# Routing columns moved out of the first walk of a graph kernel, with more buffers in the second and third

**Profiler page.** One profiled execution on the slowest core, in us unless ns is written; L12 is line 12 of the kernel. 1 busy time (PEld: TensorE's weight loads), 2 busy tenths in 40 slices (PEclk: granted clock), 3 DMA queues, 4 the chain that ended last, 5 costly groups with the idle time before them and its releaser, 6 DMA issues. The chain is left out here.

```text
span 13907.9 us, 287709 instructions
## 1 busy us (share of the span) xinstructions
PE 9797.8 (70%) x54289; PEld 6373.7 (46%) x54290; DVE 8762.4 (63%) x35577; ACT 4355.2 (31%) x15647; POOL 8589.9 (62%) x8833
## 2 busy tenths in 40 slices
PE   4556666666666666667777773677777578888887
PEld 4433333343333333344444442555555356666666
DVE  5566666664444444465555556777777667777777
ACT  0011001023333333332222221333333246666653
POOL 0067777755666666627777771677777447777750
PEclk9766666669999999979999995889989668888889
DMA  0132222222222222212222221222222334444430
GB/s 21 52 83 77 76 76 77 76 76 68 64 64 64 64 64 64 64 37 53 53 53 53 53 53 29 51 54 54 54 54 54 38 89 107 108 107 108 108 83 18
DMA packets 622431, 903.90 MB, mean 65 GB/s; under 512 B 309405, under 2 KB 448957, under 8 KB 622132
## 3 DMA queue, kind: packets, MB, share of 16 engines
q0 software_dynamic: 367040, 816.32, 23.5%
q1 hardware_dynamic: 255348, 87.11, 2.5%
HBM read 845.50 MB, written 59.83 MB: 65 GB/s over the span
## 5 line engine op out<-in xcount | busy, mean ns | idle before, releaser
L1169 POOL DMA_INDIRECT conv_got<-rows_conv,conv_record x3520 | 3459.4, 983 | 1814.4 <-issue 994.3
L1371 DVE TENSOR_TENSOR sums<-sums,bank 128x128 f32 (+3 forms) x8800 | 2769.2, 315 | 1413.2 <-PE bank L1256 1131.5
L1209 PE MATMUL bank<-sums 128*128 128x512 f16 x14064 | 3375.4, 363 | 0.0
L1310 DVE TENSOR_SCALAR sums<-sums 128x1760 f16<-128x1760 f16 x1758 | 1200.4, 683 | 2216.4 <-PE bank L1209 2211.7
L1256 PE MATMUL bank<-conv_got,conv_hot 128*128 128x128 bf16 (+1 forms) x10560 | 1341.4, 244 | 1601.8 <-DVE conv_hot L1321 1143.8
L1169 POOL DMA_INDIRECT cos_got<-rows_cos,cos_record x1760 | 1667.0, 947 | 813.7 <-issue 499.9
L1169 POOL DMA_INDIRECT msg_got<-rows_msg,msg_record x1760 | 1723.9, 979 | 683.9 <-issue 524.1
L1169 POOL DMA_INDIRECT gat_got<-rows_gat,gat_record x1760 | 1677.3, 953 | 543.1 <-issue 428.9
L1256 PEld LDWEIGHTS bank<-conv_got,conv_hot 128*128 128x128 bf16 x10560 | 801.9, 105 | 2328.1 <-DVE conv_hot L1321 1397.3
L1397 ACT ACTIVATE sums<-sums 128x128 f16<-128x128 f32 x1758 | 706.3, 402 | 3535.4 <-PE bank L1209 3507.0
L1209 PEld LDWEIGHTS bank<-sums 128*128 128x128 f16 x14064 | 1275.9, 101 | 953.5 <-issue 118.5
(11 more groups left out here) (330 smaller groups left out, 15392.0 us busy)
## 6 DMA issues: line engine op xcount, KB each, us to landing
conv_got<-rows_conv,conv_record POOLq DMA_INDIRECT x3520
msg_got<-rows_msg,msg_record POOLq DMA_INDIRECT x1760
cos_got<-rows_cos,cos_record POOLq DMA_INDIRECT x1760
gat_got<-rows_gat,gat_record POOLq DMA_INDIRECT x1760
rows_gat<-gat_rows_rows SPq DMA_DIRECT2D x98, 130.0 KB, 2.1
rows_conv<-first_part SPq DMA_DIRECT2D x14, 672.0 KB, 4.4
conv_record<-records_dst SPq DMA_DIRECT2D x440, 16.0 KB
rows_cos<-cos_rows_rows SPq DMA_DIRECT2D x98, 65.0 KB, 1.9
```

The costliest lines, as they stand in the source:

```text
L1169: pool.indirect_dma_start(out=got[:, s, 0:width], out_offset=None, in_=rows, in_offset=bass.IndirectOffsetOnAxis(ap=record[s // HU][:, s % ...
L1209: ins = pe.matmul(bank[RB + q][:, 0:size], lane[:, k % 2, :], tile_hot[:, k % 2, a:a + size], start=False, stop=True, skip_group_check=True)
L1310: dve.tensor_scalar(tile_hot[:, k % 2, :], space["tiles_h"][:, :], tile_of[:, bass.ds(first_column + n, 1)], None, ALU.is_equal).then_inc( ...
L1371: dve.tensor_tensor(row, row, bank[banks[s % len(banks)]][:, 0:row.shape[-1]].unsqueeze(1), ALU.add).then_inc(added.handle, 1)
```

**Old kernel.**

| | us |
|---|---|
| median of 3 runs | 13925.76 |
| the runs | 13908.6 to 13926.77 |
| the profiled execution's own time | 13910.05 |
| its span in the profile | 13907.9 |

**Task.**

```python
h = _graph_conv(x, s, d, W1, b1, norm_src, norm_dst)     # first walk: h[s] summed by d, also counts degrees
...
h = _graph_conv(h, s, d, W2, b2, norm_src, norm_dst)     # second walk
...
msgs = edge_weight[:, None] * h[edge_src]
agg = jax.ops.segment_sum(msgs, edge_dst, num_segments=N_NODES)    # third walk
...
out = jax.ops.segment_sum(h_src * attn[:, None], tgt, num_segments=num_nodes)   # fourth walk, summed by src
...
rst = jax.ops.segment_sum(msg, dst, num_segments=N_NODES)          # fifth walk
```

**Modification.** The first walk no longer routes. The second walk routes nine columns a turn into three buffers, the third seven into four, and TensorE's routing stage has no lag any more. In the first walk one comparison makes the one-hots of eight tiles, with float32 operands, one of them an iota copied into a PSUM bank; the comparison that prepares the ranking reads the same iota. Each engine that adds in the first two walks loads sixteen block numbers at once where it loaded eight. The clearing of the routing banks moves to the second walk.

```diff
-ROUTED = {"conv1": (2, 0, True), "conv2": (8, 2 * (T - 1), False), "msg": (6, 2 * (T - 1) + 8 * T, False)}
-ROUTE_LAG = {"conv1": 4, "conv2": 3, "msg": 3}
-ROUTE_AT = {"conv1": [4, 8], "conv2": [2 * j for j in range(8)], "msg": [0, 2, 5, 8, 10, 13]}
+ROUTED = {"conv2": (9, 0, [0, 1, 2] * 3), "msg": (7, 9 * T, [0, 1, 2, 0, 1, 2, 3])}
+ROUTE_AT = {"conv2": [0, 2, 4, 5, 7, 9, 11, 13, 14], "msg": [0, 2, 5, 7, 9, 12, 14]}
...
+    iota_far = bank[3][:, 0:P]
...
+            def slot_free(t, c, k):
+                back = next(d for d in range(1, per_turn + 1) if slot_of[(k - d) % per_turn] == slot_of[k])
+                return route_column(t, c, k) - back + 1
...
-                if c % HU == 0:
-                    eng.load(regs, block_row[0:1, bass.ds(t * U + c, HU)])
-                return eng.snap(regs[c % HU], min_val=0, max_val=NB - 1)
+                if c % len(regs) == 0:
+                    eng.load(regs, block_row[0:1, bass.ds(t * U + c, len(regs))])
+                return eng.snap(regs[c % len(regs)], min_val=0, max_val=NB - 1)
...
-                                ins = pe.matmul(bank[RB + q][:, 0:size], lane[:, k % 2, :], tile_hot[:, k % 2, a:a + size], start=False, stop=True,
+                                ins = pe.matmul(bank[RB + q][:, 0:size], lane[:, slot_of[k], :], tile_hots[slot_of[k]][:, a:a + size], start=False, stop=True,
...
-                    routing = [(route, route_lag)] if routes else []
+                    routing = [(route, 0)] if routes else []
...
-                                              iota_h[:, 0:NB].unsqueeze(1).to_broadcast([P, RC, NB]), ALU.is_equal).then_inc(rank_hot_set.handle, 1)
+                                              iota_far[:, 0:NB].unsqueeze(1).to_broadcast([P, RC, NB]), ALU.is_equal).then_inc(rank_hot_set.handle, 1)
...
-                                if late or not first or k >= 2:
-                                    if not (late and k < 2):
-                                        dve.wait_ge(routed.handle, routed.at(n - 1))
-                                    else:
-                                        dve.wait_ge(routed.handle, routed.at(route_column(t, c, 0)))
-                                dve.tensor_scalar(tile_hot[:, k % 2, :], space["tiles_h"][:, :], tile_of[:, bass.ds(first_column + n, 1)], None,
+                                if not first or slot_used(k):
+                                    dve.wait_ge(routed.handle, routed.at(slot_free(t, c, k)))
+                                dve.tensor_scalar(tile_hots[slot_of[k]], space["tiles_h"][:, :], tile_of[:, bass.ds(first_column + n, 1)], None,
...
+                        if ranks:
+                            if s % HU == 0:
+                                here = record[s // HU][:, :, 1:2].bitcast(F32).to_broadcast([P, HU, P])
+                                dve.tensor_tensor(hot[:, s:s + HU, :], here, iota_far.unsqueeze(1).to_broadcast([P, HU, P]),
+                                                  ALU.is_equal).then_inc(hot_set.handle, 1)
+                            return
```

More of the change, by code:

```diff
@@ L74 @@
 assert ST * SU == EC and NT * 2 == NB
-assert 2 * (T - 1) + (8 + 6) * T >= EC and KT <= 1 << LOWBITS
+assert (9 + 7) * T >= EC and KT <= 1 << LOWBITS
 class Signal:
@@ L238, in edge_space @@
     take("tail", "tile_hot", KT, F16)
-    take("tail", "lane_far", 2 * P)
-    take("tail", "lane_hi", P, F16)
-    take("tail", "lane_lo", P, F16)
     take("tail", "hot_hi", RC * NB, BF16)
@@ L255, in edge_space @@
     space["hot_hi"] = space["hot_hi"].rearrange("p (g c b) -> p g c b", g=2, c=RC)
-    for name in ("lane_far", "lane_hi", "lane_lo"):
-        space[name] = space[name].rearrange("p (s l) -> p s l", s=2)
     return space
@@ L1054, in layers @@
     ones_set = signal("ones_set")
+    lists_clear = signal("lists_clear")
+    lists_begun = signal("lists_begun")
     rank_hot_set = signal("rank_hot_set")
@@ L1067, in layers @@
         space[k] for k in ("tile_of", "lane_of", "code_hi", "code_lo", "hi_src", "tile_hot", "hot_hi", "place"))
-    lane_far, lane_hi, lane_lo = (space[k] for k in ("lane_far", "lane_hi", "lane_lo"))
     prefix = bank[2][:, 0:NB]
+    iota_far = bank[3][:, 0:P]
     def walk(name, key, rows, width, kind):
@@ L1081, in walk @@
         if routes:
-            per_turn, first_column, late = ROUTED[name]
-            route_at, route_lag = ROUTE_AT[name], ROUTE_LAG[name]
+            per_turn, first_column, slot_of = ROUTED[name]
+            route_at = ROUTE_AT[name]
+            slots = max(slot_of) + 1
         with ExitStack() as scope:
@@ L1098, in walk, with hots, slot_used @@
                 leaky = sb(f"{name}_leaky", [P, 2, 4, HEADS], F32, scope)
+            if routes:
+                tile_hots = [tile_hot[:, k, :] for k in range(2)]
+                tile_hots += [sb(f"{name}_tile_hot{k}", [P, KT], F16, scope)[:, :] for k in range(2, slots)]
+                lane_far = sb(f"{name}_lane_far", [P, slots, P], F32, scope)
+                lane_hi = sb(f"{name}_lane_hi", [P, slots, P], F16, scope)
+                lane_lo = sb(f"{name}_lane_lo", [P, slots, P], F16, scope)
             acc = {"conv": sums_conv, "msg": sums_msg, "cos": sums_cos, "gat": sums_gat}[kind]
             list_v = records[key].rearrange("(p c) w -> p c w", c=KT)
+            def hots(t, c):
+                return t * 2 + c // HU + 1 if ranks else t * U + c + 1
             def route_column(t, c, k):
-                return (t + c // U - late) * per_turn + k
+                return (t + c // U) * per_turn + k
+            def slot_free(t, c, k):
+                back = next(d for d in range(1, per_turn + 1) if slot_of[(k - d) % per_turn] == slot_of[k])
+                return route_column(t, c, k) - back + 1
+            def slot_used(k):
+                return slot_of[k] in slot_of[:k]
             def route_steps(t, c, first):
                 s = c % U
-                if routes and not (first and late):
+                if routes:
                     for k, at in enumerate(route_at):
@@ L1148, in body @@
                             if not first:
-                                sp.wait_ge(hot_set.handle, hot_set.at(t * U + (h + 1) * HU - U))
+                                sp.wait_ge(hot_set.handle, hot_set.at(hots(t - 1, h * HU + HU - 1)))
                                 sp.sem_inc(waits_passed.handle, 1)
@@ L1181, in _ @@
                         pe.wait_ge(ones_set.handle, ones_set.at(1))
+                        pe.matmul(prefix, ones[0:NB, :], space["place_diag"][0:NB, :], start=True, stop=True, skip_group_check=True)
+                    if name == "conv2":
+                        pe.wait_ge(lists_clear.handle, 1)
                         for q in range(4):
-                            pe.matmul(bank[RB + q][:, :], lane_hi[:, 0, :], tile_hot[:, 0, 0:512], start=True, stop=True, skip_group_check=True)
-                        pe.matmul(prefix, ones[0:NB, :], space["place_diag"][0:NB, :], start=True, stop=True, skip_group_check=True)
+                            pe.matmul(bank[RB + q][:, :], lane_hi[:, 0, :], tile_hot[:, 0, 0:512], start=True, stop=True,
+                                      skip_group_check=True).then_inc(lists_begun.handle, 1)
                     def rank(t, c, first):
@@ L1240, in multiply @@
                         if kind in ("conv", "msg"):
-                            pe.wait_ge(hot_set.handle, hot_set.at(t * U + c + 1))
+                            pe.wait_ge(hot_set.handle, hot_set.at(hots(t, c)))
                             pe.wait_ge(gathered[s].handle, gathered[s].at(t * 16 + (c // U + 1) * 16))
@@ L1267, in _ @@
                 def _(dve):
-                    regs = [dve.alloc_register(f"{name}_dve_block{j}") for j in range(HU)]
+                    regs = [dve.alloc_register(f"{name}_dve_block{j}") for j in range(U if kind == "conv" else HU)]
                     if ranks:
                         dve.memset(got[:, :, width:], 1.0)
-                        dve.memset(tile_hot[:, :, :], 0.0)
-                        dve.memset(lane_hi[:, :, :], 0.0).then_inc(ones_set.handle, 1)
+                        dve.tensor_copy(iota_far, iota[:, :]).then_inc(ones_set.handle, 1)
+                        dve.wait_ge(ones_set.handle, ones_set.at(1))
+                    if name == "conv2":
+                        dve.memset(tile_hot[:, 0, :], 0.0)
+                        dve.memset(lane_hi[:, :, :], 0.0).then_inc(lists_clear.handle, 1)
+                        dve.wait_ge(lists_begun.handle, 4)
                     dve.wait_ge(blocks_in.handle, blocks_in.at(16))
@@ L1302, in set_tile_hot @@
                                 n = route_column(t, c, k)
-                                if ranks and k == 0:
-                                    dve.wait_ge(place_split.handle, place_split.at(t * 2))
-                                if late or not first or k >= 2:
-                                    if not (late and k < 2):
```

(23 more changed lines are left out.)

**Effect.** New time over old: 0.9726, so faster.

The changed kernel takes 13541.83 us (median of 4 runs, 13534.26 to 13544.54), the kernel before on the same chip 13925.15 us: a ratio of 0.9726, 95% interval 0.971 to 0.9743, or 383 us less. The profiled execution has a span of 13541.9 us.

A forecast was written before the change was run, and what follows sets the result against it. The prediction took GpSimd's gathers to bound the first and third walks and a ring through two routing buffers the second. Savings of 480 us (second walk) and 70 us (first) gave 13926 - 550 = 13375 us, between 13270 and 13530.

The forecast's parts named there:

- the ring of waits in the second walk: Second walk: two routing buffers make VectorE and TensorE wait on each other, 25.1 us a turn though gathers need 20.1.
- three slots (buffers) and no lag together: Second walk: with both, VectorE can compare ahead while TensorE multiplies; nine columns take TensorE 18.4 us, under GpSimd.
- I expect 20.7 us a turn, some collisions included: Second walk's turn after the change, 4.4 us shorter over 110 turns: 480 us less.
- The third walk gets a seventh column, still hidden: no change: Third walk: bound by GpSimd's gathers at 20.5 us a turn, so the added column costs nothing.
- The first walk: GpSimd-bound at 20.9 us a turn; fewer VectorE comparisons falling into gathers were to give 20.3, 70 us less.
- the gather of 1.67 us: First walk: a gather takes this long when VectorE's wide comparison falls into it; two such comparisons a turn go.
- the wide comparisons read PSUM: First walk: the two new wide comparisons read PSUM, part of the expected 20.3 us a turn; no separate size given.
- The way to the other side: Slower case, 14150 us: first walk loses 2 us a turn, second stays at 25.1; chance of slower 0.04.

**Why the prediction was wrong.**

The direction was right, and so was the reading of the ring of waits in the second walk, but 13375 us with an upper bound of 13530 stands against 13541.83 measured. What failed is the price of the collisions between VectorE's comparison of 1,760 columns and GpSimd's gathers, in the second and the third walk. Step by step:

**The second walk is bound by a ring of waits, not by an engine: right, and the main cause of the gain.** Before, the turn took 25.1 us although its gathers needed 20.1. Shown by the run that changed only the routing's lag from three tiles to none in the kernel before: turn 20.4 us, 13390 us against 13898, a ratio of 0.9635 (0.9619 to 0.9651). The prediction named three slots (buffers) and no lag together; no lag is enough, and so is the third slot. In the changed kernel with the lag put back the turn was 21.3 us, and with eight of the nine columns in two slots 21.1 us. In the ring TensorE finished an old column three tiles late, VectorE waited for that buffer, and the one-hot that TensorE needed next stood behind the wait. Reading the column sooner or having a spare buffer each shortens the wait: VectorE stood idle ahead of a comparison for 1.52 us in the mean of the second walk before, for 0.46 with the lag alone taken out of the kernel before, and for 0.85 with three slots and the old lag. The whole change takes it away altogether: none of the walk's 990 comparisons waited for TensorE.

**"I expect 20.7 us a turn, some collisions included": this is the term that failed.** It was 21.7 us. The prediction took 20.1 us from the old mean gather of 0.96 us and so left 0.6 us a turn for further collisions, without a row for that price; measured are 1.6. The price belongs not to the comparison but to the place where it falls. Before, the comparison waited for TensorE (874 of 876 in the second walk, 563 of 659 in the third, by more than 0.1 us), and 8 and 33 gathers of these walks took more than 1.2 us. Freed of that wait, it begins straight after an addition, often 0.1 to 0.25 us ahead of the next gather, and such a gather takes 1.25 to 1.40 us instead of 0.95: 445 and 349 gathers took more than 1.2 us. With the comparison cut to 128 columns and all else kept, both walks ran at 20.0 us a turn with gathers of 0.95 us, though TensorE was busier than ever (461 of 500 us). With the same work in another order, the comparison ahead of the addition, the ratio fell from 0.9726 to 0.9634 (0.9618 to 0.965), so it is the place and not the work.

**"The third walk gets a seventh column, still hidden: no change": wrong by 97 us, for the same reason.** The turn went from 20.5 to 21.4 us. The seventh column itself was nearly hidden: with all seven and the comparison ahead of the addition, the turn is 20.6 us. What was put at nothing is what comes of more slots and no lag in this walk: the wait is gone here too, for all of its 770 comparisons. Which of the two did it was not tested in this walk.

**The first walk: the time was nearly right, the reason mostly not, so that part is luck.** 20.3 us a turn was forecast, 20.0 measured, 33 us to the good. The prediction put the gather of 1.67 us down to the routing comparison that falls into it. An earlier line of VectorE's timeline of the kernel before shows another, the wide comparison that prepares the ranking:

```profile
2016.60 0.97 DVE L1281 TENSOR_TENSOR sums<-sums,iota_h 128x784 bf16<-128x784 bf16 x1
```

It begins 0.18 us ahead of that gather, and all 139 gathers of over 1.5 us in the first walk before have such a ranking comparison begun ahead of them. The kernel with nothing routed in the first walk, but all comparisons as before, kept gathers of 1.53 to 1.74 us and had a turn of 21.2 us. With the old 16-bit ranking comparison and the new comparison for eight tiles the turn is 20.0 us. So what made the gain is the one comparison for eight tiles, which moves the ranking comparison from just ahead of a gather to just behind the start of one. The other reason given, that the wide comparisons read PSUM, is worth about 0.3 us a turn: with the iota read from SBUF the turn is 20.3 us.

**The way to the other side** (TensorE at its lower clock, a stalled ranking) did not come: in the second walk the granted clock stayed at 1.00, the upper level. In the first it fell from a mean of 0.67 to 0.50, the lower level, when the routing's matmuls went, and the turn still became shorter: TensorE was busy for 273 of 500 us there and did not set it.

Of the two misses, (21.7 - 20.7) x 110 = 110 us and 97 us, less the 33 us gained in the first walk, the sum is 174 us; the miss was 167 us.

The Trainium skill, page "SBUF — State Buffer", section "🔬 SBUF: two separate sides", says that while VectorE runs an operation in one of its two-port modes, GpSimd cannot write the descriptors of its DMAs. The traces agree in effect: gathers of 1.30 instead of 0.95 us under the comparison of 1,760 columns. They show neither the port nor the mode of that comparison.

**What to carry to other kernels.**

When a wait is taken out, look up what the freed instruction will run beside. Here the wait had set the phase of a VectorE operation against the gathers, and a mean taken under the old waits was no price for the new phase: read single rows by their offset to each other, not the mean duration. And where several parts of a change aim at one ring, try the smallest one alone: here one number, the lag, brought 508 us (a ratio of 0.9635), and the change as a whole, with its extra buffers, 383 (0.9726).

**What the runs showed of the hardware.**

How long a gather takes follows from the offset between its start and that of the comparison. It is read from the ends of the lines in the timelines, 400 us of each walk named; a gather that meets no comparison takes 0.95 us.

- A comparison of 1,760 columns that begins 0.1 to 0.7 us ahead of the gather: the gather ends 0.81 to 0.84 us after the comparison does (242 gathers in the second and third walk after). So the gather was held, as an estimate from 0.13 us after its start, and then ran its remaining 0.82. Example: a comparison at 4014.82 takes 0.67 and ends at 4015.49, and the gather at 4014.97 takes 1.35 and ends at 4016.32, 0.83 later.
- One that begins less than 0.1 us ahead: nothing lost, 0.94 to 0.95 us (32 gathers in the same stretches). The step is sharp: gathers went up to 1.41 us at 0.1 us ahead, and took 0.95 at 0.09.
- One that begins between 0 and 0.16 us into the gather: 0.94 to 0.96 us, nothing lost (62 gathers in the second walk of the kernel before with the lag alone changed).
- One that begins 0.16 to 0.46 us into it: the gather ends 0.12 to 0.13 us after the comparison (97 gathers in that walk, 75 in the second walk with the comparison ahead of the addition). So it was held near its end, again as an estimate. Example: a comparison at 4011.00 takes 0.68 and ends at 4011.68, and the gather at 4010.64 takes 1.16 and ends at 4011.80.
- One that begins later than 0.5 us into it, with no other ahead of it: nothing lost again, 0.94 to 0.95 us (40 gathers in the second walk after).

The ranking comparison, which has two tensors as inputs, held a gather only at the first place: ahead of one it cost 0.6 to 0.8 us, while begun 0.02 to 0.16 us into one (26 gathers of the changed kernel with that comparison back in 16 bits) it ran on past the end of the gather, and the gather took 0.94 to 0.95 us. The eight-tile comparison shows what the place of one input does: begun 0.04 to 0.13 us ahead, it came with gathers of 1.94 to 2.00 us when the iota lay in SBUF (37 in the whole first walk), and with gathers of 0.95 to 0.98 us when it lay in PSUM (33). The Trainium skill, page "SBUF — State Buffer", section "Who interferes with whom", says that a VectorE instruction with two SBUF inputs contends with a GpSimd instruction that reads SBUF, not with one that only writes it; if the gather first reads its row numbers and writes last, these rows agree, but that order inside the gather was only argued.
